# Reordering score products and VectorE's steps in a fused attention and expert kernel

## What was changed

On TensorE, the plain scores of a step follow its transposed scores at once, ahead of the step's turns and of `weigh`; in the last step the second half of the down product goes ahead of the turn that writes bank 1 of `tp`. On VectorE the parts of an iteration become functions and are called in another order; the work in each is the same.

```diff
@@ VectorE, iteration: bodies as before, now functions; new ones and the order
+                def base():          # x2 += 0.5 ff, for fin
...
+                def units_of(u):
+                    if u < 0 and cur:
+                        maximum(b, p, U + u)
+                    if u >= 0 and nxt:
+                        maximum(b + 1, 1 - p, u)
...
+                base()
                 if pair and p == 1:
                     rt.choose(dve, i - 1)
+                sums1()
+                third_keys()
+                units_of(-2)
                 place(1)
+                stats_1()
                 gated_unit(0)
-                if cur:
-                    maximum(b, p, 7)
-                (attend)
-                place(2)
+                units_of(-1)
+                units_of(0)
+                attend()
                 gated_unit(1)
-                if nxt:
-                    maximum(b + 1, 1 - p, 0)
-                (residual)
-                place(3)
-                if nxt:
-                    maximum(b + 1, 1 - p, 1)
-                (scale_q, sums2, normal_q, stats_2)
-                place(4)
+                residual()
+                sums2()
+                units_of(1)
+                stats_2()
+                scale_q()
+                normal_q()
+                place(2)
                 gated_unit(2)
-                if nxt:
-                    maximum(b + 1, 1 - p, 2)
-                (normal_x2)
-                place(5)
+                units_of(2)
+                place(3)
+                normal_x2()
                 gated_unit(3)
-                if nxt:
-                    maximum(b + 1, 1 - p, 3)
-                (cast_q)
-                if nxt:
-                    maximum(b + 1, 1 - p, 4)
-                (take_logits, compare)
-                if nxt:
-                    maximum(b + 1, 1 - p, 5)
-                if pair and p == 1:
-                    rt.place(dve, i - 1, 0)
+                units_of(3)
+                place(4)
+                cast_q()
+                units_of(4)
+                place(5)
+                units_of(5)
+                take_logits()
+                compare()
+                begin_place()
@@ TensorE, iteration, step
                     if cur:
                         scores_t(b, p, s)
+                    if s < 2 and cur:
+                        scores(b, p, U - 2 + s)
+                    elif s >= 2 and nxt:
+                        scores(b + 1, q, s - 2)
                     wb, wp, wg = (b - 1, q, G - 1) if s == 0 else (b, p, s // 2 - 1)
                     weighs = s % 2 == 0 and (prev if s == 0 else cur)
                     for f in turns:
                         f()
                     if weighs:
                         weigh(wb, wp, wg)
-                    if s < 2 and cur:
-                        scores(b, p, U - 2 + s)
-                    elif s >= 2 and nxt:
-                        scores(b + 1, q, s - 2)
                     for f in after:
                         f()
@@ TensorE, iteration, last step
-                def turns7():
+                def turn_q7():
                     if nxt:
                         pe.wait_ge(k_rows_ready, k_is + 4)
                         turn(q_tok[q], 3, 0, q_turned)
+
+                def turn_m7():
+                    if nxt:
                         pe.wait_ge(m_ready, G * (b + 1) + 2)
                         if prev:
                             pe.wait_ge(logit_ready, b)
...
-                step(7, after=[turns7] + down(1))
+                step(7, after=[turn_q7] + down(1) + [turn_m7])
```

More of the change, by code:

```diff
@@ L683, in gated_unit @@
                         v.tensor_tensor(fh[hc % 2][:], ft[:], ff[:, 1, :], ALU.mult).then_inc(fh_done, 1)
-                if fin:
-                    dve.wait_ge(fy_done, J * (b - 2))
-                    v.scalar_tensor_tensor(x2[1 - p][:], ff[:], 0.5, x2[1 - p][:], ALU.mult, ALU.add).then_inc(base_done, 1)
+                def base():
+                    if fin:
+                        dve.wait_ge(fy_done, J * (b - 2))
+                        v.scalar_tensor_tensor(x2[1 - p][:], ff[:], 0.5, x2[1 - p][:], ALU.mult, ALU.add).then_inc(base_done, 1)
@@ new lines, in sums1, with third_keys @@
+                def sums1():
+                    if nxt2:
+                        dve.wait_ge(x_ld[p], 16 * (i + 2))
+                        for j in range(J):
+                            v.bn_stats(stats1[:, j, :], x_in[p][:, j, :]).then_inc(ln1_sums, 1)
+                def third_keys():
+                    if nxt2:
+                        if not cur:
+                            dve.wait_ge(k_ones, b + 3)
+                        dve.wait_ge(c_ld[p], 16 * (i + 2))
+                        hold(dve, passed_dve, k_turned, QB * (b + 1))
+                        v.tensor_copy(part(k_tok[p], 2), c_k[p]).then_inc(k_tok_ready, 1)
@@ new lines, in stats_1, with attend @@
+                def stats_1():
+                    if nxt2:
+                        hold(dve, passed_dve, ln1_sums, J * (b + 3))
+                        for j in range(J):
+                            v.bn_aggr(mv1[:, j, :], stats1[:, j, :]).then_inc(ln1_stats, 1)
+                def attend():
+                    if prev:
+                        for j in range(J):
+                            dve.wait_ge(o_turned, J * (b - 1) + j + 1)
+                            v.reciprocal(rec[:, j, :], o_heads[j][:, :, DH]).then_inc(rec_ready, 1)
+                        for j in range(J):
+                            dve.wait_ge(rec_ready, J * (b - 1) + j + 1)
+                            v.tensor_tensor(att[:, j], o_heads[j][:, :, 0:DH], rec[:, j, :].unsqueeze(2).to_broadcast([P, H, DH]),
+                                            ALU.mult).then_inc(att_done, 1)
@@ new lines, in residual @@
+                def residual():
+                    if prev:
+                        dve.wait_ge(att_done, J * b)
+                        dve.wait_ge(res_ld, 16 * b)
+                        if fin:
+                            dve.wait_ge(base_st, 16 * (b - 2))
+                        elif not feed:
+                            dve.wait_ge(x2_st, 16 * (b - 2 - sh.EARLY))
+                        v.tensor_tensor(x2[1 - p][:], att[:].rearrange("p j h e -> p j (h e)"), x_res[:], ALU.add).then_inc(x2_done, 1)
@@ new lines, in scale_q, with sums2, normal_q @@
+                def scale_q():
+                    if nxt2:
+                        dve.wait_ge(rstd1_ready, b + 3)
+                        v.tensor_scalar(rq[:], rstd1[:], q_scale[:, bass.ds(b + 2, 1)], None, ALU.mult).then_inc(rq_ready, 1)
+                def sums2():
+                    if prev:
+                        dve.wait_ge(x2_done, b)
+                        for j in range(J):
+                            v.bn_stats(stats2[:, j, :], x2[1 - p][:, j, :]).then_inc(ln2_sums, 1)
+                def normal_q():
+                    if nxt2:
+                        dve.wait_ge(rq_ready, b + 3)
+                        for j in range(J):
+                            v.tensor_scalar(x_in[p][:, j, :], x_in[p][:, j, :], mv1[:, j, 0:1], rq[:, j:j + 1],
+                                            ALU.subtract, ALU.mult).then_inc(qf_ready, 1)
@@ new lines, in stats_2, with normal_x2 @@
+                def stats_2():
+                    if prev:
+                        hold(dve, passed_dve, ln2_sums, J * b)
+                        for j in range(J):
+                            v.bn_aggr(mv2[:, j, :], stats2[:, j, :]).then_inc(ln2_stats, 1)
+                def normal_x2():
+                    if prev:
+                        dve.wait_ge(rstd2_ready, b)
+                        wait_for(dve, xn_st, 16 * (b - 1))
+                        for j in range(J):
+                            v.tensor_scalar(xn[:, j, 0:sh.D], x2[1 - p][:, j, :], mv2[:, j, 0:1], rstd2[:, j:j + 1],
+                                            ALU.subtract, ALU.mult).then_inc(xn_done, 1)
@@ new lines, in cast_q, with take_logits @@
+                def cast_q():
+                    if nxt2:
+                        dve.wait_ge(qf_ready, J * (b + 3))
+                        hold(dve, passed_dve, m_turned, QB * (b + 1))
+                        for k in range(2):
+                            v.tensor_copy(part(q_tok[p], k), q_heads[p]).then_inc(q_tok_ready, 1)
+                def take_logits():
+                    if prev:
+                        dve.wait_ge(logit_done, b)
+                        if pair and p == 1:
+                            dve.wait_ge(rt.counted, i)
+                        v.tensor_tensor(logits[:, bass.ds(J * (b - 1), J), :],
+                                        tp[:, 1, 0:J * sh.E].rearrange("p (j e) -> p j e", j=J),
+                                        rb_sb[:].unsqueeze(1).to_broadcast([P, J, sh.E]), ALU.add).then_inc(logit_ready, 1)
+                    if pair and p == 1:
+                        rt.take(dve, i - 1, tp[:, 1, COUNTS:])
```

(64 more changed lines are left out.)

## The program it belongs to

```python
def reference(x, ctx_2048, itok_Bx1_68_817, L0_xattn_b, ...):   # weights sw*, ew*, rw, rb
    x = x + xattn(memory=ctx_2048, query=layernorm(x), b=L0_xattn_b, seq_len=itok_Bx1_68_817)
    x = x + ffn(layernorm(x), ...)

def xattn(memory, query, b, seq_len):
    k_mem, v_mem = split(memory, 2, axis=2)
    logits = einsum('bhqd,bhkd->bhqk', heads(query) * dh ** -0.5, heads(k_mem)) + b
    logits = logits + MASK_VALUE * (1 - valid)          # keys from seq_len on
    return merge(einsum('bhqk,bhkd->bhqd', softmax(logits), heads(v_mem)))

def ffn(x, sw1, sw2, sw3, ew1, ew2, ew3, rw, rb):
    shared = (silu(x @ sw1) * (x @ sw2)) @ sw3
    w, idx = top_k(softmax(x @ rw + rb), 2)
    gates = sum(w / sum(w) * one_hot(idx))
    eout = (silu(x @ ew1[e]) * (x @ ew2[e])) @ ew3[e]   # for each expert e
    return shared + sum over e of eout * gates[e]
```

## The kernel as it stood

| | before |
|---|---|
| time, median of 3 runs | 1691.06 us (1690.99 to 1697.02) |
| profiled execution: its time, its span | 1694.49 us, 1692.4 us |
| TensorE busy | 1567.4 us (93%) |
| TensorE weight loads busy | 1305.0 us (77%) |
| VectorE busy | 1235.6 us (73%) |
| ScalarE busy | 972.6 us (57%) |
| GpSimd busy | 904.0 us (53%) |

### One profiled run, no edit

How to read it: one execution, slowest core, us unless ns; L and a number is a source line. 1 busy time by engine, 2 the same in 40 slices (tenths; PEclk the granted TensorE clock), 3 DMA queues, 4 the chain that set the end, 5 groups by cost and what they waited for, 6 DMA issues and landing times. The chain is left out here.

```text
span 1692.4 us, 40708 instructions
## 1 busy us (share of the span) xinstructions
PE 1567.4 (93%) x12580; PEld 1305.0 (77%) x12580; DVE 1235.6 (73%) x2925; ACT 972.6 (57%) x1814; POOL 904.0 (53%) x1338
## 2 busy tenths in 40 slices
PE   5999999899999999989989758999999999999997
PEld 3777777777777777767777447888988888899997
DVE  6788888888888888888888754556565565656774
ACT  3765565555565555555556524555555555656774
POOL 6445666666576676666666444343443434435444
PEclk9999999999999999999999968999999999999999
DMA  5322323223232242332332446666666666657884
GB/s 213 120 76 84 125 83 125 98 91 128 81 127 91 82 136 87 115 103 81 125 100 90 138 141 192 157 148 141 164 142 156 142 141 164 145 141 175 216 225 77
DMA packets 164489, 218.56 MB, mean 129 GB/s; under 512 B 12492, under 2 KB 123596, under 8 KB 164428
## 3 DMA queue, kind: packets, MB, share of 16 engines
q1 hardware_dynamic: 136684, 181.20, 33.0%
q0 software_dynamic: 27744, 36.59, 12.8%
HBM read 141.09 MB, written 76.66 MB: 129 GB/s over the span
## 5 line engine op out<-in xcount | busy, mean ns | idle before, releaser
L1304 POOL DMA_INDIRECT out_rows<-y_out,idx x150 | 236.6, 1577 | 383.5 <-ACT y_out L1435 334.0
L659 DVE TENSOR_REDUCE negm<-s_ps 128x2 f32<-128x512 f32 x512 | 328.4, 682 | 25.8 <-PE s_ps L910 23.1
L846 ACT ACTIVATE prob<-st_ps 128x512 f32<-128x512 f32 x512 | 279.8, 603 | 39.2 <-PE st_ps L922 32.6
L858 ACT CAST k_rows<-tp 128x512 fp32r<-128x512 f32 x128 | 75.4, 589 | 190.4 <-PE tp L896 190.4
L1499 DVE TENSOR_TENSOR w_lo<-w_raw,w_hi 128x1024 fp32r<-128x1024 f32 x132 | 160.4, 1224 | 29.2 <-ACT w_hi L1424 29.2
L1380 PE MATMUL y<-w_hi,h_hi 128*128 128x256 f32 x600 | 172.1, 287 | 9.5 <-DVE h_lo L1511 9.5
L1380 PE MATMUL y<-w_hi,h_lo 128*128 128x256 f32 x600 | 170.3, 284 | 0.0
L1380 PE MATMUL y<-w_lo,h_hi 128*128 128x256 f32 x600 | 170.2, 284 | 0.0
L951 PE MATMUL ff<-fx_hi,w_hi 128*128 128x256 f32 x448 | 138.9, 310 | 31.1 <-DVE fh L683 31.1
L910 PE MATMUL s_ps<-k_rows,q_rows 64*128 64x256 f32 x1024 | 142.1, 328 | 24.3 <-DVE negm L659 21.4
L910 PEld LDWEIGHTS s_ps<-k_rows,q_rows 64*128 64x128 f32 x1024 | 87.8, 190 | 94.6 <-issue 54.4
(11 more groups left out here) (211 smaller groups left out, 4390.6 us busy)
## 6 DMA issues: line engine op xcount, KB each, us to landing
w_raw<-in_L_ffn_ew SPq DMA_DIRECT2D x129, 512.0 KB, 4.9
slot_rows<-zeros SPq DMA_DIRECT2D x43, 516.0 KB, 9.5
stages<-xn_rows SPq DMA_DIRECT2D x64, 258.0 KB, 5.0
c_in<-in_ctx SPq DMA_DIRECT2D x32, 512.0 KB, 4.2
rows<-slot_rows SPq DMA_DIRECT2D x28, 516.0 KB, 4.3
xn_rows<-xn SPq DMA_DIRECT2D x32, 258.0 KB, 2.5
x_in<-in_x SPq DMA_DIRECT2D x32, 256.0 KB, 4.5
x_res<-in_x SPq DMA_DIRECT2D x32, 256.0 KB, 2.7
```

The source lines that it names most:

```text
L659: v.tensor_reduce(negm[:, j, mine], s_ps[:, a * HALF:(a + 1) * HALF].rearrange("p (h s) -> p h s", h=2), AX.X, ALU.max, negate=True).then_ ...
L846: a.activation(prob[:, s % 4, cols], st_ps[:, cols], ACT.Exp).then_inc(exp_done, 1)
L1304: g.indirect_dma_start(out, bass.IndirectOffsetOnAxis(ap=idx[p][:, c:c + 1], axis=0), y_out[p][:, c, :], None, compute_op=ALU.add).then_in ...
```

## Measured

The edit cost 2.3% of the run time.

The change made the kernel slower: 1733.19 us median of 4 runs (1730.57 to 1734.97) against 1691.97 us, a ratio of 1.0231 with a 95% interval of 1.0214 to 1.0249.

A forecast was written before the change was run, and what follows sets the result against it. TensorE was taken to bound the attention stage. Waits removed, 2.6 us a pair, less 1.0 us of new wait gave net 1.6, about 24 us over 15 pairs, or 1667 us; taking a little less gain, it predicted 1670 us, range 1648 to 1693.

The forecast's parts named there:

- TensorE bounds the attention stage and loses time to VectorE: Attention stage: TensorE busy 560.74 of 600 us, VectorE 514.38; what TensorE still loses there are waits for VectorE.
- the waits of the scores go: Score products waiting for a maximum: 1.3 us in a pair should go, as unit 0's maxima run earlier.
- the wait of the fourth up product goes: Fourth up product: its 1.30 us wait goes, as gated unit 2 moves ahead of placing parts 3 and 4.
- the late comparison costs 1.0 us a pair, through VectorE's wait for the rank,: Odd samples: VectorE stands about 1.5 us for GpSimd's rank; 1.0 us reaches TensorE at unit 7's scores or second up product.
- the late turn costs a few tenths: TensorE's second moved-matrix turn may wait a few tenths of a us for the logits.
- the clock might give something back: Attention stage: granted clock, 0.98, could return some microseconds if fewer waits break TensorE's stream.
- The strongest way to the other side: Rank wait reaches TensorE whole, with late turn; other waits only move: about 1.3 us a pair, near 1710 us; slower 0.14.

## Afterwards

### Why the prediction was wrong

The forecast was 1670 us, faster; the kernel took 1733.19 us, 2.3% slower than 1691.97 us. The main cause is one move within the change: VectorE takes the router's logits and compares them after the maximum of unit 5 instead of before it. With that move taken back and all else of the change kept, the kernel took 1664.83 us (ratio to before 0.9841, 0.9825 to 0.9858), 68.4 us less; with that move alone made in the kernel before, it took 1769.30 us.

**That TensorE bounds the attention stage and loses time to VectorE** was right. After the change it waited 4.94 us in a pair of samples instead of 3.69 us, and ran 53 of 600 us at half clock instead of 19. With half the time at that level counted as lost, this is 2.8 instead of 1.0 us a pair; with the waits that makes about 3.1 us more, and a pair took 63.99 us instead of 60.86 us. So more of the loss came from the clock than from the waits themselves, where the forecast had counted waits alone.

**That the waits of the scores go** (1.3 us a pair) was right for the units that it spoke of: between the turn of the outputs and the third up product the waits fell from 1.26 to 0.10 us a pair. But the scores came earlier everywhere, and 0.84 us turned up again at unit 4.

**That the wait of the fourth up product goes** was the first step that failed. It rose, from 0.70 to 0.98 us on even samples and from 1.22 to 1.81 us on odd ones. The forecast let it go because gated unit 2 moves ahead of parts 3 and 4 of the placing. But the wait of 1.30 us that it took away stood on an odd sample, and these parts run on even samples alone, so there was nothing to gain from them. Counted from the first up product (averages of ten samples of a kind), gated unit 2 of an odd sample was done at 15.92 instead of 15.58 us, and TensorE came for it at 14.17 instead of 14.42 us. What made it late is the scaling of the next queries, which stood ahead of it before as well, but now waited 0.84 us for a reciprocal deviation from GpSimd. On even samples gated unit 2 did come earlier, at 15.65 instead of 17.03 us, but TensorE came earlier still, at 14.72 instead of 16.37 us.

**That the late comparison costs 1.0 us a pair, through VectorE's wait for the rank,** was the step that decided the sign. The wait came about as computed: 1.77 us on odd samples, where I had put 1.5 us. Some 0.7 us of it reached TensorE: from the first to the second up product of an odd sample it took 3.83 us, and 3.11 us with the choice of experts moved to where VectorE doesn't wait. But it wasn't the price: with the choice moved, the fourth up product waited 2.35 instead of 1.81 us, and the kernel took 1739.59 us, no less. The price of the late logits and comparison is 68.4 us, 4.9 us a pair, and most of it goes another way, which the forecast left out. GpSimd works in order, and its rank stands in front of four scatters, the next keys and the next reciprocal deviation, a chain of 15.5 us. GpSimd stood 72.9 us of 600 for the ties, where before it stood 8.6 us, and passed the delay to VectorE's queries (0.84 us of wait), to gated unit 2, and so to the fourth up product. With VectorE's comparison early again but GpSimd made to wait for the maximum of unit 5 before its rank (and the choice of experts later, so that VectorE doesn't wait for it), the kernel took 1714.25 us, 49.4 us above the 1664.83 us; the later choice can account for some 6 us of that. In the kernel before, the same move cost 77 us in part by a shorter way: there TensorE's last turn itself waited 1.46 and 1.70 us for VectorE.

**That the late turn costs a few tenths** was right as a wait (0.22 us a pair). What it cost in all may be more: with the logits taken early and the comparison still late, the kernel took 1714.57 us, 18.6 us less, or 1.3 us a pair. But GpSimd's wait for the ties fell with it (from 72.9 to 58.4 us), so this is a bound on the turn's price and not its size.

**That the clock might give something back** came out the other way, as the waits grew: it took 1.9 us a pair more. The 1.81 us wait of the odd sample left TensorE busy for 0.19 us of 2.00 us, and the next 3.5 us ran at a granted clock of 0.51. The Trainium skill, "TensorE: Matmul & The Clock Gate", Part 1, says that "the default state is throttled, and activity releases the throttle"; the trace agrees with that: the level of 1.2 GHz follows the idle time, and 1.00 is back in the stretch after that, which follows work. The length of a wait alone doesn't decide it: before the change, the waits of 1.2 to 1.5 us at the fourth up product were not once followed by a stretch at half clock, and those of 0.86 and 0.22 us ahead of the scores of unit 1 by one in five of some ten cases. Why the one and not the other, no run here shows.

The strongest way to the other side that the prediction named (1710 us: the wait for the rank reaches TensorE whole, with the late turn, while the other waits only move) had the direction, the moved waits and the late turn; the wait for the rank was not the price, and the way through GpSimd and the clock were not in it.

What of the loss goes through the deviation and what through the later splits of GpSimd (of the products that `gated_unit` writes) stays open: with the deviation made 1.3 us earlier VectorE's wait for it went, but a collision with GpSimd took its place, and the kernel took 1726.27 us. A GpSimd that scatters after its keys and deviation wasn't tried.

### What to carry to other kernels

When an instruction moves later, list who consumes its result on every engine, and follow each consumer's queue to the end: an engine that works in order passes the delay to everything behind, here 15.5 us of work for another sample, however often it idles on average. A wait on the engine that bounds the kernel is not priced by its length alone: look at the granted clock in the windows just after it. Before a wait is counted as gained, look in which iterations the work ahead of it runs at all: here parts of the routing run in every second one. Orders of two engines that feed each other are tried together; TensorE's new order alone took 1715.92 us, and with a fitting order of VectorE (the change's, but for the late logits and comparison) 1664.83 us.

### What the runs showed of the hardware

A VectorE instruction stretched where it met one of GpSimd's: with the reciprocal deviation made earlier, a subtraction of 128x8 that takes 0.18 us took 1.22 us, from 618.76 us to 619.98 us, while GpSimd's subtraction ran from 618.65 us to 619.94 us. The Trainium skill, "SBUF — State Buffer", section "SBUF: two separate sides", has a shared port pair that the one who starts first holds "for the whole instruction", between a GpSimd instruction that reads SBUF and a VectorE instruction with two SBUF inputs; this instruction has two, and the trace agrees.

The granted clock didn't follow the total idle time: with gated unit 2 placed earlier TensorE waited 4.75 us a pair and ran 87 of 600 us at half clock, with TensorE's order alone it waited 5.25 us and ran 27.5 us so.
